# The tail of a two-block convolution kernel: squares and sign tables moved to other engines, linear sums moved behind the spectrum product, the last split done in halves

## The chip, the cores and the metric

The kernel runs on one core of a Trainium2 chip. The metric is the time of one execution on the device in microseconds, lower is better. The five engines of a core (TensorE for matmuls, VectorE, ScalarE, GpSimd, and SyncE, which here issues transfers) each run a queue of their own in order, and hand work to each other through semaphores. Matmul results land in PSUM, which has eight banks of 512 fp32 columns; everything else lies in SBUF, 128 partitions wide.

## The reference, cut to what matters

`x` is 4 images of 96 channels, 32 x 32. Two blocks are added to it in turn, each on the group-normalised value.

```python
x = x + _L0_conv_ref(_gn(x), ...)   # 8 experts, top 2 per pixel: LayerNorm, 1x1, depthwise 3x3, GELU, 1x1
x = x + _L1_conv_ref(_gn(x), ...)   # the block that the tail of the kernel computes
```

The second block is what the change touches:

```python
x1 = _c1x1(x, conv1_w)                                  # 96 -> 24 channels: x_0, x_05, x_1, eight each
Fre = _frft2d(x_05.astype(C64), angle)
mag, pha = (jnp.abs(Fre), jnp.angle(Fre))
mag_out = _c1x1(_c3x3(mag * mask1, mag_s_w, mag_s_b) * mask1 + _c1x1(mag * mask2, mag_f_w, mag_f_b) * mask2, mag_w, mag_b)
pha_out = _c1x1(pha, pha_w, pha_b)
Fre_out = jax.lax.complex(mag_out * jnp.cos(pha_out), mag_out * jnp.sin(pha_out))
ifrft = jnp.abs(_frft2d(Fre_out, -angle))
fre = jnp.fft.rfft2(x_1)
fm, fp = (jnp.abs(fre), jnp.angle(fre))
mo = _c1x1(fm, conv_1_w, conv_1_b)
po = _c1x1(fp, conv_1_w, conv_1_b)
x_1o = jnp.fft.irfft2(jax.lax.complex(mo * jnp.cos(po), mo * jnp.sin(po)), s=(H, W))
x_0o = _c1x1(x_0, conv_0_w, conv_0_b)
return _c1x1(jnp.concatenate([x_0o, ifrft, x_1o], axis=1), conv2_w)
```

## The kernel before, in words

The first block takes most of the span: the pixels are sorted by expert into 71 tiles of 128, and a loop gathers, multiplies and scatters one tile after the other. The change doesn't touch it. When it has ended, the tail begins. It is one straight line of code for each engine, and the order in which an engine works is the order in which its part is written out by hand; there is no planner.

The tail, step by step. The two experts' outputs are weighted and added, turned by TensorE and added to `x`. Group norm gives `gn`. TensorE multiplies it by the first 1x1 (`u`), then by the transform matrices along both axes. ScalarE copies the result out of PSUM as `re` and `im` (`z_copied`), each 128 partitions by 512 columns in fp32: both spectra side by side.

Then magnitude and phase. GpSimd squares `re` and `im` (L641, L642) and adds the squares (`mag2`, L644); ScalarE takes the square root (L833); GpSimd multiplies the magnitude by the inner and the outer mask (L649, L651), and TensorE does the 3x3 convolution of the inner part. Meanwhile VectorE works out the angle: absolute values `ax` and `ay` (L1541, L1542), the larger of the two (L1543) and the smaller (L1544), the reciprocal (L1545), the ratio (L1546), which ScalarE turns into an arctangent (L835). VectorE then makes a table of "y over x" (L1547) and two sign tables (L1548: pi where `re` is negative; L1549: -2 where `im` is negative), and from L1551 to L1555 brings the arctangent into the right quadrant. The result is the phase (`pha_ready`).

TensorE mixes channels with small block matrices: `rmix` (magnitude and phase of the second spectrum, released to ScalarE at L840), `pmix` (phase of the first, read by VectorE at L1568 as `theta`), `mmix` (magnitude of the first). VectorE reduces `theta` to the range of the sine (L1580 to L1584, `angle_ready`) and takes its absolute value (L1586). ScalarE takes sine and cosine and copies the amplitude (L845 to L850). VectorE multiplies the two into `yc` (L1589, L1590).

The third eighth of the channels needs no transform: its weights are folded with the last 1x1 into `fold2`, and `linear(g)`, for eight groups of 512 columns, is one matmul into a PSUM bank given by `LIN_BANK` and one VectorE add into the result (L1573). Each group is released by `lin_ready` and counted in `lin_added`, so that a bank is not written before its last contents have been read. Before the change VectorE adds groups 0 to 3 (`LIN_EARLY` = 4) between `theta` and L1580, and groups 4 to 7 behind `yc`.

TensorE then multiplies `yc` back along one axis (`r`, copied by ScalarE) and the other (`s`). ScalarE squares `s` (L866), VectorE adds the two halves (L1594), ScalarE takes the square root (L870) into `mix`, and copies the second spectrum's result beside it (L868). `mix` is split for the last matmul: ScalarE copies it twice into `mix_parts`, rounded (L873, L874), VectorE writes what the rounding lost (L1597). For each of eight groups of four columns TensorE turns `mix_parts` (`turn_mix`, four transposes, L1224), ScalarE copies the turned group out (L877), TensorE projects it (`project_mix`), VectorE adds it to the result (L1603) and SyncE stores it. Before the change four groups are turned ahead of the first projection, and each projection g is followed by the turning of group g + 4.

`keep_warm(bank, n)` is n matmuls whose result nobody reads, put where TensorE would otherwise wait. Every fp32 matmul shows as two records in the profile.

Of the kernel before, what the change touches and what calls it, by code (L numbers as in the profile page):

```python
# [21 lines left out]
NG = W // GW  # L22
# [130 lines left out]
def program(nc, x, gain, ln_b, w1, dw, bdw, w2, b2, wg, bg, conv1, conv1_t, conv0_t, conv0_b, conv2_t,  # L153
# [6 lines left out]
    with ctx:  # L160
# [10 lines left out]
        def sem(name):  # L171
            return ctx.enter_context(nc.semaphore(name))
# [218 lines left out]
        squared, c1_padded = sem("squared"), sem("c1_padded")  # L391
# [32 lines left out]
        LIN_BANK = (1, 2, 3, 4, 0, 3, 5, 6)  # L424
# [6 lines left out]
        LIN_EARLY = 4  # L431
# [89 lines left out]
        def _(pool):  # L521
# [118 lines left out]
            pool.wait_ge(z_copied, 2)  # L640
            pool.tensor_tensor(re_2, re, re, ALU.mult).then_inc(squared, 1)  # L641
            pool.tensor_tensor(im_2, im, im, ALU.mult).then_inc(squared, 1)  # L642
            pool.wait_ge(squared, 2)
            pool.tensor_tensor(mag2, re_2, im_2, ALU.add).then_inc(mag2_ready, 1)  # L644
            pool.wait_ge(mag_ready, 1)
# [10 lines left out]
        def _(act):  # L656
# [174 lines left out]

            act.wait_ge(mag2_ready, 1)
# [39 lines left out]
            high = mix_parts[:, :, 0:2 * CH].rearrange("p w c -> p c w")  # L872
            act.activation(high, mix, ACT.Copy).then_inc(mix_high, 1)  # L873
            act.activation(mix_parts[:, :, 4 * CH:PARTS].rearrange("p w c -> p c w"), mix, ACT.Copy).then_inc(mix_high, 1)  # L874
# [7 lines left out]
        def _(pe):  # L882
# [3 lines left out]
            def keep_warm(bank, n):  # L886
                for _ in range(n):
                    mm(ps[:, bank, 0:3 * 128], ident, k_sb[:, :])
# [262 lines left out]
            def linear(g):  # L1151
                if g == 5:
                    pe.wait_ge(lin_added, 3)
                mm(ps[0:C, LIN_BANK[g], :], fold2, gn[:, g * 512:(g + 1) * 512]).then_inc(lin_ready, 1)

# [34 lines left out]
            last.then_inc(mmix_ready, 1)  # L1190
            linear(4)
            pe.wait_ge(lin_added, 1)
            keep_warm(1, 5)
            pe.wait_ge(angle_ready, 1)
            linear(5)
            for g in range(6, NG):
                linear(g)
            pe.wait_ge(lin_added, 4)
# [9 lines left out]
            pe.wait_ge(lin_added, NG)  # L1208
# [6 lines left out]

            keep_warm(5, 4)
# [3 lines left out]
            def turn_mix(g):  # L1220
                if g >= 4:
                    pe.wait_ge(mixt_copied, g - 3)
                for i in range(GW):
                    last = pe.transpose(ps[0:PARTS, 4 + g % 4, i * P:(i + 1) * P], mix_f32[:, g * GW + i, :], ident)  # L1224
                last.then_inc(mixt_ready, 1)
# [8 lines left out]
            for g in range(4):  # L1234
                turn_mix(g)
            for g in range(NG):
                project_mix(g)
                if g + 4 < NG:
                    turn_mix(g + 4)
# [3 lines left out]
        def _(dve):  # L1243
# [304 lines left out]
            step(dve.tensor_scalar(ax, re, 0.0, PI, ALU.is_lt, ALU.mult))  # L1548
            step(dve.tensor_scalar(ay, im, 0.0, -2.0, ALU.is_lt, ALU.mult))  # L1549
# [3 lines left out]
            step(dve.tensor_tensor(e1, ax, e1, ALU.subtract))  # L1553
            step(dve.scalar_tensor_tensor(e1, e1, -1.0, e1, ALU.mult, ALU.max))
            dve.scalar_tensor_tensor(mp[:, :, 1, :], ay, 1.0, e1, ALU.add, ALU.mult).then_inc(pha_ready, 1)  # L1555
# [20 lines left out]
            dve.wait_ge(small_copied, 2)  # L1576
            for g in range(LIN_EARLY):
                linear(g)
# [7 lines left out]
            dve.scalar_tensor_tensor(mag2, theta, -1.0, theta, ALU.mult, ALU.max).then_inc(angle_ready, 1)  # L1586
            dve.wait_ge(amp_ready, 1)
# [3 lines left out]
            for g in range(LIN_EARLY, NG):  # L1591
# [4 lines left out]
            dve.wait_ge(mix_high, 1)  # L1596
            dve.tensor_tensor(mix_parts[:, :, 2 * CH:4 * CH], mix.rearrange("p c w -> p w c"), mix_parts[:, :, 0:2 * CH],  # L1597
                              ALU.subtract).then_inc(mix_low, 1)
# [52 lines left out]
```

## Time and profile before

| | us |
|---|---|
| three runs | 548.71, 549.81, 549.51 |
| median of the runs | 549.51 |
| the profiled execution's own time | 545.83 |
| its span, first to last record | 544.0 |
| mean granted TensorE clock, share of full | 0.97 |

| engine | busy us | share of the span |
|---|---|---|
| TensorE (matmul) | 491.7 | 90% |
| VectorE | 388.6 | 71% |
| ScalarE | 206.8 | 38% |
| GpSimd | 213.1 | 39% |

The profile is of one execution. Times in it count from the start of the span; the tail's part from the forward transforms on begins at about 479 us. A duration is the engine's busy time of the instruction, waiting inside it included. The granted clock is a share of 2.4 GHz: 1.00 is 2.4 GHz and 0.50 is 1.2 GHz.

### The profile page before, as it was taken

To read this page: it belongs to the slowest core of one execution; us is meant where nothing else is said; L and a number is where in the kernel's file an instruction comes from. 1 tells how busy PE (TensorE), PEld (TensorE's weight loads), DVE (VectorE), ACT (ScalarE), POOL (GpSimd) and SP (SyncE) were. 2 spreads that over 40 slices of the span, in tenths; PEclk is the share of its full clock that TensorE was granted. 3 is DMA by queue.
4 is the path that set the end of the run, shared out by engine and by line. 5 is a ranking of instruction groups with operands and counts; after the bars stand their busy time and mean duration, and the time that the engine had idled before them with its cause. 6 is when DMAs were issued, how large, how long until landed. Compare 5 with 4: busy or idle time off the path is not lost.

```text
span 544.0 us, 10237 instructions
## 1 busy us (share of the span) xinstructions
PE 491.7 (90%) x2813; PEld 429.3 (79%) x2814; DVE 388.6 (71%) x612; ACT 206.8 (38%) x506; POOL 213.1 (39%) x242
## 2 busy tenths in 40 slices
PE   1987886899999999999999999999999996888786
PEld 0775774699999999999999999999999973475543
DVE  4879999678777777776777677777777724846754
ACT  1477887133333332333332333323333305143144
POOL 0413663234443334443434443334443239864000
PEclk9986998999999999999999999999999997899899
DMA  7701951877786666666666666676677248000003
GB/s 198 216 1 40 196 119 54 212 208 211 204 215 202 202 197 200 199 198 197 200 206 192 193 206 199 200 204 192 199 202 199 76 124 303 1 1 1 0 0 116
DMA packets 57680, 85.43 MB, mean 157 GB/s; under 512 B 8324, under 2 KB 48900, under 8 KB 57430
## 3 DMA queue, kind: packets, MB, share of 16 engines
q1 hardware_dynamic: 48740, 49.05, 32.8%
q0 software_dynamic: 7952, 35.23, 22.1%
q10 hardware_dynamic: 962, 0.83, 0.6%
q8 instruction: 13, 0.21, 0.2%
q14 instruction: 13, 0.11, 0.1%
HBM read 42.84 MB, written 10.13 MB: 97 GB/s over the span
## 4 chain that ended last, share of the span: by engine, by line
PE 73%; DVE 10%; DMA 9%; ACT 4%; issue 2%; SPq 1%; DVEq 0%; POOL 0%; ACTq 0%; POOLq 0%
PE ps L884 67%; DMA hoods<-turn 4%; PE ps L1019 4%; DMA arena<-in_x 2%; DMA arena<-in_w 1%; DMA mixed<-loop_sb,dst_idx 1%; PE ps L1224 1%; DMA tail<-mixed 1%; SPq L485 1%; PE ps L953 1%; DVE hood L1535 1%; DVE tail L1545 1%; ACT tail L797 1%; DVE hood L1573 0%; DVE tail L1583 0%
## 5 line engine op out<-in xcount | busy, mean ns | idle before, releaser
L884 PE MATMUL ps<-wt_parts,hood_parts 128*128 x852 | 184.1, 351 | 2.2 <-DVE hood_parts L1498 2.0
L884 PEld LDWEIGHTS ps<-wt_parts,hood_parts 128*128 128x128 f32 x852 | 142.6, 189 | 4.1 <-issue 3.9
L582 POOL DMA_INDIRECT mixed<-loop_sb,dst_idx x71 | 69.9, 985 | 172.1 <-DVE loop_sb L1488 168.1
L1482 DVE STREAM_TRANSPOSE ps<-hood 128x896 f32<-128x896 f32 x70 | 128.4, 1834 | 7.8 <-issue 2.8
L764 ACT ACTIVATE loop_sb<-ps 128x384 f32<-128x384 f32 x71 | 34.8, 491 | 214.5 <-PE ps L884 214.5
L1492 DVE COPY loop_sb<-ps 128x384 f32<-128x384 f32 x71 | 39.5, 557 | 66.6 <-PE ps L1019 66.5
L884 PEld LDWEIGHTS ps<-w_sb,loop_sb 128*128 128x128 f32 x426 | 58.6, 191 | 19.6 <-issue 1.0
L884 PE MATMUL ps<-wt_high,hood_parts 128*128 x284 | 72.3, 336 | 0.0
L577 POOL DMA_INDIRECT hood<-hoods,src_idx x48 | 47.5, 989 | 38.8 <-DMA hood<-hood 14.8
L884 PE MATMUL ps<-w_sb,loop_sb 128*128 x426 | 57.2, 270 | 0.7 <-DVE loop_sb L1492 0.7
L884 PE MATMUL ps<-wt_whole,loop_sb 128*128 x142 | 57.3, 484 | 0.0
L768 ACT ACTIVATE hood_parts<-ps 128x512 fp32r<-128x512 f32 x71 | 42.5, 598 | 24.7 <-DVE ps L1482 18.2
L1495 DVE TENSOR_TENSOR hood_parts<-ps,hood_parts 128x512 fp32r<-128x512 f32 x71 | 48.4, 682 | 4.3 <-ACT hood_parts L768 4.2
L884 PE MATMUL ps<-k_sb 128*128 128x384 f32 x102 | 40.5, 551 | 12.1 <-DMA k_sb<-in_const 9.8
L884 PEld LDWEIGHTS ps<-wt_high,hood_parts 128*128 128x128 f32 x284 | 51.3, 188 | 0.0
L884 PE MATMUL ps<-whole_parts,hood_parts 128*128 x142 | 47.7, 336 | 0.0
L884 PEld LDWEIGHTS ps<-k_sb 128*128 128x128 f32 x102 | 21.1, 215 | 26.1 <-DMA k_sb<-in_const 9.5
L1019 PE MATMUL ps<-k_sb,loop_sb 128*128 128x128 f32 x213 | 34.9, 273 | 0.0
L1488 DVE TENSOR_TENSOR loop_sb<-ps,b_sb 128x96 f32<-128x96 f32 x71 | 18.1, 255 | 21.6 <-PE ps L884 21.6
L953 PE MATMUL ps<-k_sb,hood 128*128 128x128 f32 x126 | 24.5, 324 | 6.4 <-ACT wt_parts L702 3.8
L1019 PEld LDWEIGHTS ps<-k_sb,loop_sb 128*128 128x128 f32 x213 | 27.5, 140 | 2.6
L1498 DVE TENSOR_TENSOR hood_parts<-ps,hood_parts 128x256 fp32r<-128x256 f32 x71 | 29.5, 415 | 0.0
(254 smaller groups left out, 648.3 us busy)
## 6 DMA issues: line engine op xcount, KB each, us to landing
hood<-hood SPq DMA_DIRECT2D x188, 112.0 KB
hood<-loop_sb SPq DMA_DIRECT2D x92, 112.0 KB
hoods<-turn SPq DMA_DIRECT2D x4, 1164.0 KB, 17.0
tail<-mixed SPq DMA_DIRECT2D x8, 384.0 KB, 5.5
w_sb<-in_w SPq DMA_DIRECT2D x1, 1152.0 KB, 10.7
hood<-in_x SPq DMA_DIRECT2D x1, 1152.0 KB, 7.2
out<-hood SPq DMA_DIRECT2D x6, 192.0 KB, 2.1
mixed<-loop_sb,dst_idx POOLq DMA_INDIRECT x71, 3.2
```

The costliest lines, as they stand in the source:

```text
L577: pool.indirect_dma_start(rows_sb[t % SLOT][:, 0:ROW], None, hoods[:, :], bass.IndirectOffsetOnAxis(ap=src_idx[:, t:t + 1], axis=0)).then_ ...
L582: pool.indirect_dma_start(mixed[:, :], bass.IndirectOffsetOnAxis(ap=dst_idx[:, t:t + 1], axis=0), res[:, t % RING, :], None).then_inc(scat ...
L764: act.activation(hid, ps[:, 4 + s % 2, 0:INNER], ACT.Gelu).then_inc(gelu_ready, 1)
L768: act.activation(hood_r[:, s % 2, 0:KA, :], first_bank, ACT.Copy).then_inc(hood_high, 1)
L884: return pe.matmul(o, lhsT, rhs, start=first, stop=last, **more)
L953: last = pe.matmul(ps[:, a, (k % KA) * 128:(k % KA + 1) * 128], v[:, k, :], ident, start=k % KA == 0, stop=k % KA == KA - 1 or k == KC - 1 ...
L1019: last = pe.transpose(ps[:, 6, j * 128:(j + 1) * 128], hid[:, j * 128:(j + 1) * 128], ident)
L1482: dve.transpose(turned.rearrange("p (k i t) -> p t k i", k=KC, t=QUART), quarters_sb[s % TURN].rearrange("p (t j k) -> p t k j", t=QUART, ...
L1488: dve.tensor_tensor(res[:, (s - 3) % RING, :], ps[:, 7, 0:C], b2_sb[:, bass.ds(e, 1), :].rearrange("p a c -> p (a c)"), ALU.add).then_inc( ...
L1492: dve.tensor_copy(hid_t, ps[:, 6, 0:INNER]).then_inc(hid_copied, 1)
L1495: dve.tensor_tensor(hood_r[:, s % 2, KS:KS + KA, :], turned[:, 0:KA * 128].rearrange("p (k i) -> p k i", i=128), hood_r[:, s % 2, 0:KA, :] ...
L1498: dve.tensor_tensor(hood_r[:, s % 2, KS + KA:2 * KS, :], turned[:, KA * 128:KS * 128].rearrange("p (k i) -> p k i", i=128), hood_r[:, s % ...
```

## The change

Six edits, all in the tail.

- ScalarE takes the two squares; GpSimd keeps the sum of them.
- GpSimd makes the two sign tables, in `re_2` and `im_2`, which the squares no longer need; VectorE waits for them (`signs_ready`) and reads them there.
- VectorE adds two linear groups (`LIN_EARLY` = 2) behind the absolute value at L1586 and the other six behind `yc`.
- TensorE does linear groups 4, 5 and 6 ahead of the `r` matmuls and group 7 behind them, in new banks; `keep_warm` ahead of them moves to bank 0 and in front of group 4, and the waits on `lin_added` move with the banks.
- `mix_parts` is written in two halves of the columns; the transposes of the second half wait for the second half.
- Two groups are turned ahead of the first projection instead of four, and projection g is followed by group g + 2.

```diff
-        LIN_BANK = (1, 2, 3, 4, 0, 3, 5, 6)
+        LIN_BANK = (1, 2, 3, 4, 0, 5, 6, 7)
-        LIN_EARLY = 4
+        LIN_EARLY = 2
...
-            pool.wait_ge(z_copied, 2)
-            pool.tensor_tensor(re_2, re, re, ALU.mult).then_inc(squared, 1)
-            pool.tensor_tensor(im_2, im, im, ALU.mult).then_inc(squared, 1)
-            pool.wait_ge(squared, 2)
+            pool.wait_ge(squared, 1)
             pool.tensor_tensor(mag2, re_2, im_2, ALU.add).then_inc(mag2_ready, 1)
+            pool.wait_ge(mag2_ready, 1)
+            pool.tensor_scalar(re_2, re, 0.0, PI, ALU.is_lt, ALU.mult)
+            pool.tensor_scalar(im_2, im, 0.0, -2.0, ALU.is_lt, ALU.mult).then_inc(signs_ready, 1)
             pool.wait_ge(mag_ready, 1)
...
+            act.wait_ge(z_copied, 2)
+            act.activation(re_2, re, ACT.Square)
+            act.activation(im_2, im, ACT.Square).then_inc(squared, 1)
             act.wait_ge(mag2_ready, 1)
...
-            high = mix_parts[:, :, 0:2 * CH].rearrange("p w c -> p c w")
-            act.activation(high, mix, ACT.Copy).then_inc(mix_high, 1)
-            act.activation(mix_parts[:, :, 4 * CH:PARTS].rearrange("p w c -> p c w"), mix, ACT.Copy).then_inc(mix_high, 1)
+            for h in range(2):
+                at = slice(h * W // 2, (h + 1) * W // 2)
+                v = mix[:, :, at]
+                act.activation(mix_parts[:, at, 0:2 * CH].rearrange("p w c -> p c w"), v, ACT.Copy).then_inc(mix_high, 1)
+                act.activation(mix_parts[:, at, 4 * CH:PARTS].rearrange("p w c -> p c w"), v, ACT.Copy).then_inc(mix_high, 1)
...
             def linear(g):
-                if g == 5:
-                    pe.wait_ge(lin_added, 3)
...
+            keep_warm(0, 5)
             linear(4)
-            pe.wait_ge(lin_added, 1)
-            keep_warm(1, 5)
             pe.wait_ge(angle_ready, 1)
             linear(5)
-            for g in range(6, NG):
-                linear(g)
-            pe.wait_ge(lin_added, 4)
+            linear(6)
+            pe.wait_ge(lin_added, 2)
 
             pe.wait_ge(yc_ready, 1)
...
-            pe.wait_ge(lin_added, NG)
+            linear(7)
+            pe.wait_ge(lin_added, 4)
             pe.wait_ge(r_copied, 1)
...
+            pe.wait_ge(lin_added, NG)
             keep_warm(5, 4)
...
             def turn_mix(g):
+                if g == NG // 2:
+                    pe.wait_ge(mix_high, 4)
+                    pe.wait_ge(mix_low, 2)
...
-            for g in range(4):
+            for g in range(2):
                 turn_mix(g)
             for g in range(NG):
                 project_mix(g)
-                if g + 4 < NG:
-                    turn_mix(g + 4)
+                if g + 2 < NG:
+                    turn_mix(g + 2)
...
             step(dve.tensor_tensor(e2, ay, ax, ALU.is_gt))
-            step(dve.tensor_scalar(ax, re, 0.0, PI, ALU.is_lt, ALU.mult))
-            step(dve.tensor_scalar(ay, im, 0.0, -2.0, ALU.is_lt, ALU.mult))
+            dve.wait_ge(signs_ready, 1)
             dve.wait_ge(atan_ready, 1)
...
-            dve.wait_ge(small_copied, 2)
-            for g in range(LIN_EARLY):
-                linear(g)
             dve.wait_ge(rmix_copied, 1)
...
             dve.scalar_tensor_tensor(mag2, theta, -1.0, theta, ALU.mult, ALU.max).then_inc(angle_ready, 1)
+            dve.wait_ge(small_copied, 2)
+            for g in range(LIN_EARLY):
+                linear(g)
             dve.wait_ge(amp_ready, 1)
...
-            dve.wait_ge(mix_high, 1)
-            dve.tensor_tensor(mix_parts[:, :, 2 * CH:4 * CH], mix.rearrange("p c w -> p w c"), mix_parts[:, :, 0:2 * CH],
-                              ALU.subtract).then_inc(mix_low, 1)
+            for h in range(2):
+                dve.wait_ge(mix_high, 2 * h + 1)
+                at = slice(h * W // 2, (h + 1) * W // 2)
+                dve.tensor_tensor(mix_parts[:, at, 2 * CH:4 * CH], mix[:, :, at].rearrange("p c w -> p w c"), mix_parts[:, at, 0:2 * CH],
+                                  ALU.subtract).then_inc(mix_low, 1)
```

## Rows read from the trace of the kernel before

**Rows 1.** The page's head: the span.

```profile
span 544.0 us, 10237 instructions
```

**Rows 2.** The chain that ended last, tail: start us, us, what.

```profile
498.85 3.27 DVE tail L1545
...
508.06 4.41 PE ps L884 x16
...
513.13 2.72 DVE hood L1573 x4
...
522.87 3.71 PE ps L884 x16
...
530.20 1.10 ACT tail_parts L873
```

**Rows 3.** Timeline from 493 to 499: start us, us, engine, line, operation, tiles, idle before.

```profile
493.60 0.69 DVE L1541 SCALAR_TENSOR_TENSOR tail<-tail 128x512 f32<-128x512 f32 x1 [10.54 <-ACT tail L830]
...
493.64 1.54 POOL L641 TENSOR_TENSOR tail<-tail 128x512 f32<-128x512 f32 x1 [7.81 <-ACT tail L830]
...
494.21 1.53 DVE L1542 SCALAR_TENSOR_TENSOR tail<-tail 128x512 f32<-128x512 f32 x1
...
495.77 1.41 DVE L1543 SCALAR_TENSOR_TENSOR tail<-tail 128x512 f32<-128x512 f32 x1
...
496.71 1.60 POOL L644 TENSOR_TENSOR tail<-tail 128x512 f32<-128x512 f32 x1
...
497.21 1.64 DVE L1544 TENSOR_TENSOR tail<-tail 128x512 f32<-128x512 f32 x1
498.34 0.63 ACT L833 ACTIVATE tail<-tail 128x512 f32<-128x512 f32 x1 [3.47 <-POOL tail L644]
```

**Rows 4.** GpSimd's groups in the tail by form: count, busy us, mean ns, idle before.

```profile
L613 POOL TENSOR_TENSOR tail_rest<-tail_rest 128x256 f32<-128x256 f32 x11 | 8.0, 726 | 0.9
...
L540 POOL TENSOR_TENSOR grstd<-gvar,half 96x4 f32<-96x4 f32 x1 | 1.1, 1051 | 0.9 <-DVE gvar L1270 0.9
```

**Rows 5.** Timeline from 502 to 512.

```profile
502.87 0.63 ACT L835 ACTIVATE tail<-tail 128x512 f32<-128x512 f32 x1 [2.61 <-DVE tail L1546]
...
503.94 0.61 PE L884 MATMUL ps<-tail,tail_rest 128*128 128x128 f32 x4
504.40 0.69 DVE L1551 SCALAR_TENSOR_TENSOR tail<-tail 128x512 f32<-128x512 f32 x1
...
508.06 6.15 PE L884 MATMUL ps<-tail,tail_rest 128*128 128x256 f32 x26 [3.51 <-DVE tail L1555]
...
511.60 0.37 ACT L840 ACTIVATE tail<-ps,tail_rest 128x128 f32<-128x128 f32 x1 [8.09 <-PE ps L884]
```

**Rows 6.** Stretches of 1 us: busy time of each engine, granted clock, DMA share, GB/s.

```profile
508.00:509.00 1.00, 0.94 (x2) 0.83 (x3) 1.00 (x5) 0.00 (x0) 0.00 (x0) 0.50 0.00 0
...
518.00:519.00 1.00, 0.00 (x0) 0.00 (x0) 0.93 (x3) 0.00 (x0) 0.00 (x0) 1.00 0.00 0
```

**Rows 7.** Timeline from 519 to 541.

```profile
519.40 2.81 PE L884 MATMUL ps<-tail,tail_rest 96*96 96x512 f32 x6 [1.97 <-DVEq L1585]
519.44 0.69 DVE L1586 SCALAR_TENSOR_TENSOR tail<-tail 128x512 f32<-128x512 f32 x1 [0.15 <-DVE tail L1584]
...
521.43 0.69 DVE L1589 TENSOR_TENSOR tail<-tail 128x512 f32<-128x512 f32 x1 [1.30 <-ACT tail L850]
...
526.40 2.74 PE L884 MATMUL ps<-tail,tail_rest 128*128 128x512 f32 x8
...
528.98 2.74 PE L884 MATMUL ps<-k_sb 128*128 128x384 f32 x8
...
532.49 1.91 PE L1224 MATMUL ps<-k_sb,tail_parts 128*48 128x128 f32 x16 [0.77 <-ACT tail_parts L874]
...
538.23 0.59 ACT L877 ACTIVATE tail_parts<-ps 48x512 fp32r<-48x512 f32 x1 [0.36 <-PE ps L1224]
...
539.84 1.27 DVE L1603 TENSOR_TENSOR tail<-tail,ps 96x512 f32<-96x512 f32 x2
```

More of the change, by code:

```diff
@@ L390, in program @@
         shift_ready, gn_shared = sem("shift_ready"), sem("gn_shared")
-        squared, c1_padded = sem("squared"), sem("c1_padded")
+        squared, c1_padded, signs_ready = sem("squared"), sem("c1_padded"), sem("signs_ready")
         masked, conv_ready, comb_ready, pmix_ready, rmix_ready, mmix_ready = (
@@ L1552, in _ @@
             step(dve.scalar_tensor_tensor(e1, e1, -1.0, e1, ALU.mult, ALU.max))
-            step(dve.tensor_tensor(e1, ax, e1, ALU.subtract))
+            step(dve.tensor_tensor(e1, re_2, e1, ALU.subtract))
             step(dve.scalar_tensor_tensor(e1, e1, -1.0, e1, ALU.mult, ALU.max))
-            dve.scalar_tensor_tensor(mp[:, :, 1, :], ay, 1.0, e1, ALU.add, ALU.mult).then_inc(pha_ready, 1)
+            dve.scalar_tensor_tensor(mp[:, :, 1, :], im_2, 1.0, e1, ALU.add, ALU.mult).then_inc(pha_ready, 1)
             dve.wait_ge(conv_ready, 1)
```

## The prediction

> **What bounds the kernel now.** I first read the page's head for the span and then the chain that ended last, because the change touches only the tail and an edit there is worth what it takes off that chain [rows 1, 2]. The chain shows that from the end of the forward transforms (493.6 us) to the last add one engine at a time carries the end: VectorE through the angle of the spectrum (including the long reciprocal), TensorE through the mixing matmuls, VectorE through four linear sums and the range reduction, TensorE through the inverse transforms, ScalarE through the splitting of `mix`, TensorE through the transposes and projections. TensorE is the busiest engine of the span, but in this tail it is mostly waiting. The timeline then gives the price of each piece, and the windows the granted clock. Three things stand out.
>
> First, VectorE instructions of one size and kind have two prices. L1541, which starts just ahead of GpSimd's first square, takes 0.69 us; L1542, L1543 and L1544, each beside a GpSimd instruction, take 1.53, 1.41 and 1.64 us. GpSimd's own 512-column instructions take about 1.6 us there [rows 3], while 256 columns take 0.73 us on average [rows 4]. One waits for the other in turn.
>
> Second, TensorE is idle from the end of the 3x3 convolution (503.94 + 0.61 = 504.55) until the phase arrives at 508.06, 3.51 us [rows 5]. In that idle time the granted clock falls from 2.4 to 1.2 GHz (0.50 for 508 to 509) [rows 6], so the phase mixing `rmix`, which begins then, runs at half rate: ScalarE is released by it at 511.60 [rows 5].
>
> Third, four `linear` adds (2.72 us) stand in VectorE's queue between `theta` and the range reduction [rows 2], although nothing soon needs them.
>
> **The change, part by part.** *Squares on ScalarE.* Two ScalarE instructions of 128x512 replace two of GpSimd; such an instruction from SBUF takes 0.63 us [rows 3]. From 493.60 both end near 494.8, beside L1541 and L1542. GpSimd now has nothing until its addition, so I give L1542 the uncontended 0.69 and let it end at 494.90 instead of 495.74. The addition runs from about 494.85 to 495.85; L1543 meets it and keeps its 1.42, ending near 496.35. L1544 meets the first of GpSimd's two new sign instructions. GpSimd's `tensor_scalar` has no row in this trace. Per 512 columns I bound it below by the 0.73 of 256 columns taken as if it were the whole price, and above by the 1.60 of the contended addition; I take about 0.7, since it reads one tensor where those rows read two, and L1544 ends near 497.65 instead of 498.85. **Saved: 1.20.** Bounds: 1.79 if L1544 is not blocked (0.69), 0.85 if it costs its 1.64 again, 0 if all three still meet something. The reciprocal I leave at its 3.27 [rows 2]: it reads one tensor, and GpSimd's masks ran beside it before, as the second sign instruction will.
>
> The Trainium skill, in "SBUF — State Buffer", section "Who interferes with whom", says that a VectorE instruction with two SBUF inputs and a GpSimd instruction that reads SBUF share a port by an exclusive lock, so the later one waits for the whole of the other. This speaks against the change's sign tables, which bring two more GpSimd readers; by that rule the first blocks L1544 and the second falls on the one-input reciprocal, which would not be held. The doubled prices of L1542 to L1544 agree with it.
>
> *Sign tables on GpSimd.* The chain before goes from L1546 through three further VectorE steps to L1551 at 504.40. Without the two sign tables L1551 waits only for the arctangent, released by L1546 and done at 502.87 + 0.63 = 503.50 [rows 5], so it starts 0.03 later. **Saved: 504.40 - 503.53 = 0.87.** The sign tables themselves are due some 6 us after they start and so hidden; but they now stand ahead of the masks in GpSimd's queue. Masks began when the root was done, at 498.34 + 0.63 = 498.97 [rows 3]. In the new order: addition done at 495.85, signs done between 497.4 and 499.1, masks started between 498.2 and 499.1, so the convolution ends between 503.8 and 504.55. The phase is ready at 508.06 - 2.07 = 505.99. The cover is therefore 1.4 us at least, and the signs would have to cost over 2.3 us each before they cost anything. A table load ahead of the squares, if one is put there, would use the same cover.
>
> *The clock.* TensorE's idle time ahead of `rmix` shrinks from 3.51 to between 1.4 and 2.2 us. The only other wait of that size in the tail, 1.97 us ahead of the linear matmuls [rows 7], left the clock at 1.00 (518 to 519) [rows 6]. So I take `rmix` at 2.4 GHz. Its eight records of 256 columns took 511.60 - 508.06 = 3.54; sixteen such records at full clock take 3.71 [rows 2], eight 1.85. **Saved: 1.70.** Bounds: 0, if the clock falls as before, and 1.70.
>
> *Six linear sums behind `yc`.* The range reduction moves up by the 2.72 of the four sums. Two sums now follow the absolute value at L1586, at 0.68 each, beside ScalarE's sine, cosine and amplitude. Before, L1589 waited for ScalarE until 521.43, 1.99 after L1586 began at 519.44 [rows 7]; the new VectorE path is 0.69 + 1.36 = 2.05, so hardly later. **Saved: 2.65.** TensorE has `keep_warm`, then three `linear` matmuls at 0.94 in that time (2.81 for three, rows 7), which end before `yc`. The other six sums follow `yc` and end before the next thing that VectorE owes, `s3`; two of them must be done ahead of TensorE's `s` matmul, 3.5 us later.
>
> *The halves and the last `linear`.* I count from the first inverse matmul (522.87 before, Y). The transposes began at Y + 9.62 [rows 7]. They waited for ScalarE's two copies (1.10 each, started at 530.20, rows 2). Halves let the first transposes start after two half copies; I work the copies out at 0.55 each, so about 1.1 us sooner. But TensorE gets there later: inverse matmuls 3.53 (526.40 - 522.87), now `linear(7)` 0.94, then `s` 2.58 (528.98 - 526.40) and `keep_warm` 2.74, together Y + 9.79. ScalarE, itself held some 0.4 by the later `s`, would have the first half ready at about Y + 9.2. So the gain of the halves is hidden behind TensorE's own queue. **Lost: 0.17.**
>
> *Two groups ahead.* Before, the first four groups' transposes (1.91 us, rows 7) ran ahead of the first projection; after, two. A projection plus a group of transposes is 0.95 either way, so the sum of TensorE's work stays. At the front the first add comes 0.6 earlier, which nobody waits for. At the back the last projection now follows its own transposes through ScalarE's copy (0.59, rows 7) instead of standing ready. Walking it through, projection 0 starts 1.27 after the transposes, the pace is 0.95 to projection 6, and the last add ends about 8.8 after the start instead of 8.6 (539.84 + 1.27 - 532.49, rows 7). **Lost: 0.17.** The output transfers leave more evenly; I count nothing for that (bounds 0 to 0.3).
>
> **Sum.** 1.20 + 0.87 + 1.70 + 2.65 - 0.17 - 0.17 = 6.08 us. Against the profiled execution (545.83, span 544.0) that is 539.75; the runs' median is 549.51, 3.7 above it, in a place that the profile doesn't show, and I carry the difference over unchanged: **543.4 us**.
>
> **Rivals.** *The clock still falls.* For it: it did fall in this very place, and what is left of the idle time may be enough. Against: the 1.97 us wait without a fall. Then 1.70 is gone: 4.38, **545.1**. *GpSimd goes on holding VectorE*: the sign instructions are slower than I think, or the addition meets two VectorE instructions; the 1.20 goes to nothing: **544.6**, and with the clock too 546.3. *The shorter lead gives time back:* from projection g-2 to projection g go 0.40 + 0.55 + 0.13 + 0.59, some 1.7 us, against a pace of two groups of 1.9; if hand-overs cost 0.3 more than I think, each pair of groups loses 0.1, and if ScalarE's half copies are still in the way, up to 1 us in all: **544.4**. *Slow signs, the other side:* a comparison on GpSimd may be far from an addition. Its power of four columns takes 1.05 us [rows 4]. From 2.3 us each they hold the masks and so the convolution; from about 5.3 each the convolution ends at 512.1, where `rmix`, at full clock, makes up no more than what the other parts save (4.0), and the kernel is slower; at 7 us each by 3.4: **552.9**. The addition's 1.6 speaks against it.
>
> The Trainium skill, in "GPSIMD Engine Reference", section 3.1, gives 12 cycles an element for code that branches on data; worked out as an estimate, 512 columns at its 1.2 GHz are 5.1 us an instruction, which would put the result within 0.2% of before. No row here shows a comparison on GpSimd; its section 4.1 puts one-input work near line rate, which would make it under 0.6.
>
> **How the numbers follow.** About 0.2% (1.1 us) is what a measurement of this kernel can tell from no change. Chances: my sum 0.50; the clock falls 0.24; GpSimd goes on holding VectorE 0.12 (half of it with the clock); lead gives back 0.08; slow signs 0.06, half of that slower. Only the slow signs leave the faster side, and something unseen of equal size may too: faster 0.92, same 0.05, slower 0.03. Low end: L1544 free (0.6) and even transfers (0.3), 542.5, with half a microsecond for the scatter of the runs (548.71 to 549.81): 541.9. High end: clock and port both lost, 546.3, with the same scatter: 546.8.
>
> **What would show it.** After: L1542 at 0.69 and L1544 under 1.3; L1551 within 0.1 of the arctangent's end; the sign instructions under 1 us; clock 1.00 through `rmix`, ScalarE released by it about 1.9 after the phase; the range reduction right behind `theta`; no gap between `keep_warm` and the first transpose; the first add earlier against the first transpose, the last one not. I am wrong if the convolution comes to end behind the phase, if the clock falls, or if a new wait stands before a projection.

## The result, and the profile after

The changed kernel took 541.78 us (median of four runs, 540.83 to 542.47) against 549.27 for the kernel before (four runs, 548.71 to 549.81): a ratio of 0.9862, 95% interval 0.9841 to 0.9884, 7.5 us faster. The forecast was 543.4 with a range of 541.9 to 546.8, so the result lies just below the range. Timed again beside the kernel before in a later set of runs (e5 below), the ratio was 0.9924 (0.9897 to 0.9952), 543.95 against 547.88, some 4 us. The two intervals do not meet; how far the difference between them can be traced is part of what follows. The profiled execution of the changed kernel has a span of 540.7, against 544.0 [rows 1], 3.3 less.

From here on times are also counted from the end of ScalarE's last copy of the transform (L829 after, L830 before; its start plus its duration). That takes out everything ahead of that point. From that point to the end of the span the changed kernel took 46.05 us in its first profile, where the kernel before took 50.44.

First the chain that ended last, of the changed kernel (start us, us, what).

```profile
495.31 0.53 ACT tail L834
...
495.91 1.26 POOL tail L641
...
497.26 2.25 POOL tail L643
499.51 1.90 POOLq L160
501.41 0.83 POOL tail_rest L649 x2
502.24 1.15 POOL tail L651
...
503.52 8.07 PE ps L889 x48
...
511.62 0.62 DVE tail L1573 x2
...
519.38 9.71 PE ps L889 x34
529.09 0.45 PE ps L1230 x4
```

Where VectorE's reciprocal stood before [rows 2], the chain now goes through GpSimd: sum of squares, two sign tables, masks, and then the convolution. The four linear sums (2.72 in rows 2) are gone from it. At the end it goes straight from TensorE's idle matmuls into the transposes, without a wait for ScalarE's split.

The timeline of the same stretch (VectorE's lines have moved: L1548 was L1542, L1549 was L1543, L1550 was L1544, L1553 was L1547, L1556 was L1551):

```profile
495.29 0.68 DVE L1548 SCALAR_TENSOR_TENSOR tail<-tail 128x512 f32<-128x512 f32 x1
...
495.91 1.26 POOL L641 TENSOR_TENSOR tail<-tail 128x512 f32<-128x512 f32 x1 [9.85 <-ACT tail L834]
496.01 1.71 DVE L1549 SCALAR_TENSOR_TENSOR tail<-tail 128x512 f32<-128x512 f32 x1
...
497.26 2.25 POOL L643 TENSOR_SCALAR tail<-tail 128x512 f32<-128x512 f32 x1
...
497.75 0.98 DVE L1550 TENSOR_TENSOR tail<-tail 128x512 f32<-128x512 f32 x1
...
498.66 3.34 DVE L1551 RECIPROCAL tail<-tail 128x512 f32<-128x512 f32 x1
499.50 1.91 POOL L644 TENSOR_SCALAR tail<-tail 128x512 f32<-128x512 f32 x1
...
502.21 1.17 POOL L651 TENSOR_TENSOR tail<-tail,tail_rest 128x256 f32<-128x256 f32 x1
502.72 1.21 DVE L1553 TENSOR_TENSOR tail<-tail 128x512 f32<-128x512 f32 x1
502.83 0.63 ACT L838 ACTIVATE tail<-tail 128x512 f32<-128x512 f32 x1 [3.69 <-DVE tail L1552]
...
503.52 2.60 PE L889 MATMUL ps<-tail_rest 128*128 128x128 f32 x12 [2.57 <-POOL tail L651]
503.96 0.69 DVE L1556 SCALAR_TENSOR_TENSOR tail<-tail 128x512 f32<-128x512 f32 x1
```

For comparison, the reciprocal, the last mask, the start of the convolution and the table of "y over x" in the kernel before, whose copy of the transform ends at 493.56:

```profile
498.78 3.34 DVE L1545 RECIPROCAL tail<-tail 128x512 f32<-128x512 f32 x1
499.87 0.72 POOL L651 TENSOR_TENSOR tail<-tail,tail_rest 128x256 f32<-128x256 f32 x1
500.74 1.58 PE L884 MATMUL ps<-tail_rest 128*128 128x128 f32 x12 [0.87 <-POOL tail L651]
502.76 0.68 DVE L1547 TENSOR_TENSOR tail<-tail 128x512 f32<-128x512 f32 x1
```

L1548 is down to 0.68 as forecast, L1550 to 0.98. But the two sign tables take 2.25 and 1.91 where the forecast had 0.7 each. The masks behind them end 8.73 us after the copy of the transform (502.21 + 1.17 - 494.65), against 7.03 in the kernel before (499.87 + 0.72 - 493.56). TensorE stands idle for 2.57 ahead of the convolution, against 0.87. And the last mask (L651) now runs beside L1553, which takes 1.21 where it took 0.68 before (L1547 there), so that L1556 waits for L1553 and not for the arctangent.

The granted clock of the changed kernel in that stretch (each line: the stretch and its length; busy us of TensorE, its weight loads, VectorE, ScalarE and GpSimd; then the granted clock, the DMA share and GB/s):

```profile
503.00:504.00 1.00, 0.47 (x4) 0.51 (x4) 0.96 (x2) 0.46 (x1) 0.38 (x1) 0.93 0.00 0
504.00:505.00 1.00, 1.00 (x6) 1.00 (x6) 0.97 (x2) 0.00 (x0) 0.00 (x0) 0.50 0.08 16
...
508.00:509.00 1.00, 1.00 (x10) 0.99 (x9) 0.00 (x0) 0.00 (x0) 0.00 (x0) 1.00 0.00 0
```

It fell here too, only now under the convolution (0.50) instead of under the phase mixing, which runs at 1.00 again.

### The profile page after: what moved, and what is told of

The parts are those of the page before. It is cut to its first block, busy times and chain, and to the rows that moved or that the text cites. A ratio compares the mean times of both kernels' runs of the same rounds, so it can differ in the third digit from the quotient of the medians.

```text
span 540.7 us, 10241 instructions
## 1 busy us (share of the span) xinstructions
PE 492.1 (91%) x2813; PEld 429.9 (80%) x2814; DVE 387.0 (72%) x611; ACT 208.4 (39%) x510; POOL 213.6 (40%) x242
## 3 DMA queue, kind: packets, MB, share of 16 engines
q1 hardware_dynamic: 48740, 49.05, 33.1%
## 4 chain that ended last, share of the span: by engine, by line
PE 75%; DVE 11%; DMA 4%; issue 4%; ACT 3%; POOL 1%; SPq 1%; POOLq 0%; ACTq 0%; DVEq 0%
PE ps L889 69%; PE ps L1024 4%; DVE arena L1389 2%; DMA arena<-in_x 1%; DVE hood L1312 1%; DMA arena<-in_w 1%; DMA tail<-mixed 1%; DVE stats L1263 1%; DVE hood L1541 1%; DMA mixed<-loop_sb,dst_idx 1%; PE ps L1230 1%; PE ps L958 1%; POOL tail L643 0%; DVE tail L1585 0%; POOLq L160 0%
## 5 line engine op out<-in xcount | busy, mean ns | idle before, releaser
L1501 DVE TENSOR_TENSOR hood_parts<-ps,hood_parts 128x512 fp32r<-128x512 f32 x71 | 48.4, 681 | 4.3 <-ACT hood_parts L768 4.0
L577 POOL DMA_INDIRECT loop_sb<-hoods,src_idx x23 | 22.8, 989 | 17.2 <-DMA hood<-loop_sb 11.5
```

The costliest lines, as they stand in the source:

```text
L577: pool.indirect_dma_start(rows_sb[t % SLOT][:, 0:ROW], None, hoods[:, :], bass.IndirectOffsetOnAxis(ap=src_idx[:, t:t + 1], axis=0)).then_ ...
L1501: dve.tensor_tensor(hood_r[:, s % 2, KS:KS + KA, :], turned[:, 0:KA * 128].rearrange("p (k i) -> p k i", i=128), hood_r[:, s % 2, 0:KA, :] ...
```

## The experiments

Twelve runs. Each trace gives the same landmarks, in us after the copy of the transform (start or end of the instruction named, less the end of that copy):

| | phase ready | `rmix` released | sine starts | `yc` ready | first transpose | last add | end |
|---|---|---|---|---|---|---|---|
| before | 14.44 | 18.04 | 25.82 | 29.16 | 38.93 | 47.55 | 50.44 |
| before again (e1) | 14.42 | 16.51 | 24.29 | 27.64 | 37.38 | 46.00 | 49.05 |
| changed | 12.91 | 16.08 | 21.23 | 24.58 | 34.28 | 43.22 | 46.05 |
| changed again (e5) | 12.91 | 15.00 | 20.16 | 23.50 | 33.20 | 42.14 | 44.96 |
| warm ahead of the convolution (e3) | 12.90 | 14.99 | 20.14 | 23.50 | 33.19 | 42.13 | 45.34 |
| masks first (e4) | 12.62 | 16.40 | 21.55 | 24.90 | 34.60 | 43.54 | 46.25 |
| masks first, warm (e6) | 12.62 | 14.71 | 19.86 | 23.21 | 32.90 | 41.85 | 44.92 |
| linear sums alone (e7) | 14.43 | 18.20 | 23.35 | 26.69 | 37.01 | 45.64 | 48.59 |
| price of a sign table (e2) | 12.96 | 15.05 | 20.20 | 23.55 | 33.25 | 42.18 | 44.98 |
| four ahead (e8) | 12.91 | 14.99 | 20.15 | 23.50 | 33.19 | 41.81 | 44.79 |
| signs on VectorE (e9) | 12.94 | 16.63 | 21.86 | 25.20 | 34.91 | 43.81 | 46.57 |
| halves alone (e10) | 14.43 | 16.52 | 24.31 | 27.65 | 36.50 | 45.12 | 48.05 |
| warm, lead, three idle (e11) | 12.62 | 14.71 | 19.86 | 23.21 | 32.62 | 41.22 | 44.05 |
| last linear behind `s` (e12) | 12.63 | 14.72 | 19.87 | 23.22 | 32.22 | 40.81 | 43.72 |

Where the same kernel was profiled twice, the steps between landmarks repeat to 0.03 us, but for two: from the phase to the release of `rmix` (3.60 and 2.09 before, 3.17 and 2.09 changed), in which the clock fell or did not, and from the last add to the end (2.89 and 3.05 before).

**e1, the kernel before once more.** No edit.

> The kernel before, unchanged, profiled once more. Its first profiled execution took 545.83 us, the median of its runs is 549.27. Theory 1 (the difference of 3.4 us lies in the tail, where TensorE's clock falls more or less often from one execution to the next): this one is near 549 and from the copy of the transform to the end it takes about 53.8 us, against 50.4 in the first profile. Theory 2 (it lies ahead of the tail): the tail again takes 50.4, and the stretch before 493.6 is longer by about 3.4.

It took 546.9 us. The tail took 49.05, not 50.4 and not 53.8: neither theory whole. The clock stayed up in the same wait in which it had fallen before, and that is worth 1.5 us; and the copy of the transform ended at 496.05 instead of 493.56. Stretches of 1 us of this run:

```profile
508.00:509.00 1.00, 0.00 (x0) 0.00 (x0) 0.97 (x2) 0.00 (x0) 0.00 (x0) 1.00 0.00 0
509.00:510.00 1.00, 0.00 (x0) 0.00 (x0) 0.93 (x3) 0.00 (x0) 0.00 (x0) 1.00 0.00 0
510.00:511.00 1.00, 0.47 (x2) 0.45 (x3) 1.00 (x4) 0.00 (x0) 0.00 (x0) 1.00 0.00 0
511.00:512.00 1.00, 1.00 (x7) 0.87 (x6) 0.93 (x3) 0.00 (x0) 0.00 (x0) 1.00 0.00 0
```

TensorE is as idle as in the first profile, 3.50 us, and the clock is 1.00 throughout. So the fall that the prediction gave to the change as 1.70 is a matter of chance in the kernel before.

**e2, the price of a sign table.** Four instructions into a free buffer while VectorE is idle:

```diff
+            pool.tensor_tensor(mag2, probe[0], probe[1], ALU.add).then_inc(priced, 1)
+            pool.tensor_scalar(mag2, probe[0], 0.0, PI, ALU.is_lt, ALU.mult).then_inc(priced, 1)
+            pool.tensor_scalar(mag2, probe[0], 0.5, PI, ALU.add, ALU.mult).then_inc(priced, 1)
+            pool.tensor_scalar(mag2, probe[0], PI, None, ALU.mult).then_inc(priced, 1)
```

> Four extra GpSimd instructions of 128x512 on constants, while VectorE is idle and GpSimd would wait: an addition of two tensors, a sign table (compare, then multiply), an add-then-multiply, a single multiply. Theory A (the compare on GpSimd is slow by itself): the addition takes about 1.0 us, the sign table about 1.9, and the add-then-multiply shows whether the compare or the second operation costs. Theory B (the sign tables were slow because VectorE held the port): alone the sign table takes 0.7 or less. The time stays that of the changed kernel.

GpSimd's timeline of that run, the four lines in the order of the diff and then the kernel's own two sign tables:

```profile
486.63 1.26 POOL L642 TENSOR_TENSOR tail<-tail_rest 128x512 f32<-128x512 f32 x1
487.98 1.96 POOL L644 TENSOR_SCALAR tail<-tail_rest 128x512 f32<-128x512 f32 x1
490.02 0.62 POOL L646 TENSOR_SCALAR tail<-tail_rest 128x512 f32<-128x512 f32 x1
490.72 1.50 POOL L648 TENSOR_SCALAR tail<-tail_rest 128x512 f32<-128x512 f32 x1
...
497.10 2.25 POOL L653 TENSOR_SCALAR tail<-tail 128x512 f32<-128x512 f32 x1
499.32 1.92 POOL L654 TENSOR_SCALAR tail<-tail 128x512 f32<-128x512 f32 x1
```

A sign table costs 1.96 alone, so it is slow by itself; beside VectorE the kernel's first one takes 0.29 more and the second nothing. Theory A holds for the sign table (it had 1.9); the addition took 1.26 and not 1.0. An add and a multiply in one instruction take 0.62, so a second operation alone does not make an instruction slow. Why a single multiply takes 1.50 these runs do not show.

**e3, warm ahead of the convolution.**

```diff
-            keep_warm(7, 4)
+            keep_warm(7, 9)
             pe.wait_ge(kron_ready, 4 * FCH + 2)
```

> The changed kernel with nine instead of four idle matmuls ahead of the convolution, so that TensorE does not stand idle while the masks are late. Theory A (the late masks cost mainly through the clock, which falls in the wait of 2.57 us): the convolution runs at 2.4 GHz, 3.8 us instead of 5.4, and ends near the phase; the time falls by about 1.4, to 540.4. Rival (the clock does not matter here, the masks are late by themselves): no change, 541.8.

By the landmarks `rmix` is released at 14.99 instead of 16.08, 1.1 less. By the runs the time is 544.1 (ratio to before 0.9906, 0.9868 to 0.9943), which says nothing, as the same kernel without the edit took 543.95 in e5 and released `rmix` at 15.00. In an execution in which the clock stays up there is nothing to gain. Whether the idle matmuls remove the loss where there is one, a single profile without a fall does not show: three profiles of the same wait without them (e2, e5, e8) had no fall either.

**e4, masks first.** The sign tables go behind the masks in GpSimd's queue, and VectorE waits for each just ahead of its use:

```diff
-            pool.wait_ge(mag2_ready, 1)
-            pool.tensor_scalar(re_2, re, 0.0, PI, ALU.is_lt, ALU.mult)
-            pool.tensor_scalar(im_2, im, 0.0, -2.0, ALU.is_lt, ALU.mult).then_inc(signs_ready, 1)
...
             pool.tensor_tensor(mout, mp[:, 0:FCH, 0, :], cst(MASK_OUT).unsqueeze(1).to_broadcast([128, FCH, P]),
                                ALU.mult).then_inc(masked, 1)
+            pool.tensor_scalar(re_2, re, 0.0, PI, ALU.is_lt, ALU.mult).then_inc(signs_ready, 1)
+            pool.tensor_scalar(im_2, im, 0.0, -2.0, ALU.is_lt, ALU.mult).then_inc(signs_ready, 1)
...
```

> The changed kernel with the masks ahead of the sign tables on GpSimd, the sign tables each waited for just ahead of its use. Theory A: the convolution starts about 3.3 us earlier and ends about 504, the phase comes at the same time or 0.3 earlier, but TensorE is then idle for over 3 us, the clock falls and the phase mixing takes 3.5 instead of 1.75: about the same time as the changed kernel, 541.5 to 542. Rival (the order on GpSimd is the whole loss): 1.4 to 1.7 faster, about 540.2.

543.54 us (0.9911, 0.9876 to 0.9946). The phase came 0.29 earlier, TensorE idled 2.81 ahead of `rmix`, the clock fell in the profiled execution, and `rmix` was released 3.78 after the phase. The runs, within 1.9 us either way, cannot tell theory A from its rival; the profile goes with theory A: the last add came at 43.54, against 43.22 and 42.14 in the two profiles of the changed kernel. What the earlier order gains apart from the clock is the 0.29.

**e5, the changed kernel again.** No edit.

> The changed kernel, unchanged, timed beside the kernel before on one chip. The traces so far give the tail of the changed kernel 45.0 to 46.1 us and that of the kernel before 49.1 to 50.4, a difference of 4.1 to 4.4; the medians of the first timing differ by 7.5. Theory 1 (the rest of the 7.5 is scatter of the expert loop and of the start, which the change does not touch): 4 to 5 us faster here. Rival (something outside the tail became faster): 7 to 8 faster again.

543.95 against 547.88; 0.9924. Theory 1. The rows of ScalarE's GELU, one for each tile of the expert loop, show where executions differ ahead of the tail: the first and last start of 71, of before, of the changed kernel, of e1, of e5 and of e12.

```profile
L764 ACT ACTIVATE loop_sb<-ps x71: 490/490/512, 106.0 to 442.7; 128x384 f32<-128x384 f32 x71
```

```profile
L764 ACT ACTIVATE loop_sb<-ps x71: 490/490/512, 105.2 to 443.7; 128x384 f32<-128x384 f32 x71
```

```profile
L764 ACT ACTIVATE loop_sb<-ps x71: 490/490/512, 106.1 to 445.5; 128x384 f32<-128x384 f32 x71
```

```profile
L764 ACT ACTIVATE loop_sb<-ps x71: 490/490/512, 106.9 to 444.4; 128x384 f32<-128x384 f32 x71
```

```profile
L763 ACT ACTIVATE loop_sb<-ps x71: 491/491/510, 105.8 to 446.7; 128x384 f32<-128x384 f32 x71
```

The loop, in which these kernels do not differ, took 336.7, 338.5, 339.4, 337.5 and 340.9 us. That is 4 us of scatter, as much as the change is worth.

**e6, masks first and warm.** As e4, with four idle matmuls ahead of the wait for the phase:

```diff
+            keep_warm(7, 4)
             pe.wait_ge(pha_ready, 1)
```

> Masks ahead of the sign tables as in the earlier run, and four idle matmuls between the convolution and the phase. Theory A (the wait ahead of the phase mixing lets the clock fall, and this is all that the earlier order lost): the clock stays at 1.00, the phase mixing takes 1.8, and the tail takes about 44.4 us in every execution, against 45.0 to 46.1. Rival: the idle matmuls end behind the phase and hold it up, 45 or more.

`rmix` was released 2.09 after the phase, as in the other profiles at full clock (I had reckoned 1.8, without the hand-overs), and the last add came at 41.85; 543.67 us (0.9916, 0.9885 to 0.9946). In this one profile the first theory holds for the clock; the tail, 44.92, was 0.5 longer than forecast.

**e7, the linear sums alone.** The kernel before with `LIN_EARLY` = 2, the new banks and the new places of the linear matmuls and sums, as in the diff of the change.

> The kernel before with the move of the linear sums alone. From theta to the sine the time falls from 6.28 to 3.65 us, from the sine to yc it stays, and the last linear matmul holds up the square of s by about 0.5, of which idle matmuls hide nothing here, as the splitting is not halved: the transposes come about 0.5 later after yc. Tail 2.1 shorter than before with the same clock: 47.0 (no fall) to 48.4 (fall). Rival (the moved sums stand in the way of something else): less than 1.5.

546.02 us (0.9972, 0.9949 to 0.9995). Theta to the sine took 3.65, `yc` to the first transpose 10.32 instead of 9.77: both as expected. The tail, 48.59 with the clock fallen, is 1.85 shorter than the 50.44 of before (2.1 expected, 48.4).

**e8, four ahead again.**

```diff
-            for g in range(2):
+            for g in range(4):
                 turn_mix(g)
             for g in range(NG):
                 project_mix(g)
-                if g + 2 < NG:
-                    turn_mix(g + 2)
+                if g + 4 < NG:
+                    turn_mix(g + 4)
```

> The changed kernel with four groups turned ahead of the first projection again. Theory (the shorter lead costs at the end, because the last projection waits for its own transposes): from the first transpose to the last add 8.6 instead of 8.95 us. Rival (the lead does not matter, or the halves need it, as the copies of the second half are still in the way): 8.9 or more.

8.62 from the first transpose to the last add, against 8.94. The halves don't need the shorter lead.

**e9, the sign tables back on VectorE.** VectorE makes them behind its third step, as before, and GpSimd none:

```diff
-            pool.wait_ge(mag2_ready, 1)
-            pool.tensor_scalar(re_2, re, 0.0, PI, ALU.is_lt, ALU.mult)
-            pool.tensor_scalar(im_2, im, 0.0, -2.0, ALU.is_lt, ALU.mult).then_inc(signs_ready, 1)
...
-            dve.wait_ge(signs_ready, 1)
+            step(dve.tensor_scalar(ax, re, 0.0, PI, ALU.is_lt, ALU.mult))
+            step(dve.tensor_scalar(ay, im, 0.0, -2.0, ALU.is_lt, ALU.mult))
             dve.wait_ge(atan_ready, 1)
```

> The changed kernel with the two sign tables back on VectorE, all else as changed. Theory A (on GpSimd they cost as much as they save): the masks end 5.2 us after the copy of the transform instead of 8.7, the third step of VectorE behind the reciprocal is no longer held up by a mask, and the phase comes at 12.9, as in the changed kernel (12.91), although VectorE does two instructions more. Rival (the sign tables on GpSimd save their 0.87): the phase at 13.5 or later.

The phase came at 12.94, against 12.91. VectorE's timeline:

```profile
499.14 3.35 DVE L1548 RECIPROCAL tail<-tail 128x512 f32<-128x512 f32 x1
502.52 0.69 DVE L1549 TENSOR_TENSOR tail<-tail 128x512 f32<-128x512 f32 x1
503.13 0.69 DVE L1550 TENSOR_TENSOR tail<-tail 128x512 f32<-128x512 f32 x1
503.85 0.43 DVE L1551 TENSOR_SCALAR tail<-tail 128x512 f32<-128x512 f32 x1
504.31 0.43 DVE L1552 TENSOR_SCALAR tail<-tail 128x512 f32<-128x512 f32 x1
504.77 0.69 DVE L1554 SCALAR_TENSOR_TENSOR tail<-tail 128x512 f32<-128x512 f32 x1
```

The two tables cost 0.92 there, and the reciprocal starts 3.71 after the copy of the transform instead of 4.01, the step behind it is not stretched. Moving them to GpSimd gained 0.03. In this profile the clock fell ahead of `rmix`, after 3.11 us without work for TensorE: released 3.69 after the phase.

**e10, the halves alone.** The kernel before with `mix_parts` written in halves, as in the diff, four groups ahead.

> The kernel before with the splitting in halves alone. Theory (in the full change the halves are hidden because the last linear matmul came into TensorE's queue): here that matmul is not in the way, and the first transpose comes 9.1 us after yc instead of 9.77. Rival (the halves gain nothing in any case): 9.7.

The first transpose came 8.85 after `yc`, against 9.74 in e1 with the same clock: 0.89 gained (0.67 expected), with the last linear matmul out of the way. The four idle matmuls are still there, and the transposes follow them without a wait, 0.1 after the first half is ready:

```profile
529.06 2.74 PE L886 MATMUL ps<-k_sb 128*128 128x384 f32 x8
...
530.95 0.60 DVE L1604 TENSOR_TENSOR tail_parts<-tail,tail_parts 128x256 fp32r<-128x256 f32 x1 [1.16 <-ACT tail_parts L875]
...
531.65 1.91 PE L1229 MATMUL ps<-k_sb,tail_parts 128*48 128x128 f32 x16
```

**e11 and e12, two versions made of these parts.** e11 is e6 with four groups ahead (e8) and

```diff
-            keep_warm(5, 4)
+            keep_warm(5, 3)
             pe.wait_ge(mix_high, 2)
```

> The changed kernel with the masks first, four idle matmuls ahead of the phase mixing, four groups turned ahead, and three instead of four idle matmuls ahead of the transposes. By the parts measured: first transpose about 9.3 after yc instead of 9.7, last add 0.3 sooner after it; last add about 41.1 after the copy of the transform instead of 42.1, tail about 44.1; 1 us faster than the changed kernel (543.9 on this measure), 543. Rival (TensorE's clock falls in the transposes without the fourth idle matmul): last add at 42 or later.

541.66 us, 0.9872 (0.9834 to 0.9911) against 548.56 for before, timed beside it; first transpose 9.41 after `yc`, 0.28 sooner with one idle matmul less, and last add at 41.22. In e12 the last linear group gets out of the way of `s`:

```diff
-            linear(7)
             pe.wait_ge(lin_added, 4)
...
-            pe.wait_ge(lin_added, NG)
-            keep_warm(5, 4)
+            linear(7)
+            pe.wait_ge(lin_added, 6)
+            keep_warm(5, 1)
+            pe.wait_ge(lin_added, NG)
             pe.wait_ge(mix_high, 2)
...
-            for g in range(LIN_EARLY, NG):
+            for g in range(LIN_EARLY, NG - 1):
                 linear(g)
...
             dve.tensor_tensor(s3, s2[:, 0, :], s2[:, 1, :], ALU.add).then_inc(s3_ready, 1)
+            linear(NG - 1)
```

> As the run before, but the last linear group goes behind the s matmuls on TensorE and behind the sum of the squares on VectorE, with one idle matmul ahead of the transposes. Theory (the last linear matmul holds up the square of s by 0.5): the square starts 5.96 after yc instead of 6.45, the first transpose 8.8, the last add about 40.6 after the copy of the transform, tail 43.5. Rival (the add of the last group holds up something on VectorE): no gain over the run before.

539.95 us (539.69 to 542.39), 0.9838 (0.9803 to 0.9873): the lowest median of all. ScalarE's square of `s` starts 5.96 after `yc`, the first transpose comes 9.0 after it (0.2 later than forecast), the last add at 40.81. Between e12 and e11 the intervals overlap; what separates them is the landmarks, 0.41.

## Why the prediction was right or wrong

The direction was right, the time lay 0.1 us below the range. That it lay so near is luck: by the landmarks the change is worth some 4 us and not the 6.1 forecast, while the first timing showed 7.5. Three steps failed.

**"the runs' median is 549.51, 3.7 above it ... I carry the difference over unchanged."** This is the step that put the result outside. Over three later sets of runs the kernel before had medians of 548.75, 547.88 and 548.56, with single runs from 544.68 to 551.98. The changed kernel's four runs of the first timing, 541.78, lie 2.2 below its median in e5. The range allowed half a microsecond for scatter, taken from three runs that lay close together. The loop alone varied by 4 us between profiles. By the tails the change is worth 4.1 us (49.05 to 44.96, both at full clock in this stretch) to 4.4 (50.44 to 46.05, both with one fall), and e5's difference of 3.9 agrees. That the further 3.6 of the first timing are scatter of loop and start is what the profiles and e5 speak for; the executions of the first timing of the kernel before have no traces here beyond the one, so for them it is not shown.

**"The clock ... Saved: 1.70."** Mis-sized as an effect of the change. With the clock up in both (e1, e5), `rmix` is released 2.09 after the phase before and after, so the term is 0; between the first two profiles, with one fall each, it is 0.43 (3.60 to 3.17). The prediction asked what the shorter wait ahead of `rmix` does to the clock. It did not ask the same of the wait ahead of the convolution, which grew from 0.87 to 2.57. Ahead of `rmix` the clock fell after 3.50 or 3.51 us of idle time in two profiles of four (before and e7; not e1, e10), and after 2.81 (e4) and 3.11 (e9) in the one profile of each; ahead of the convolution, after 2.56 to 2.62, in one of four (the changed kernel; not e2, e5, e8). Where idle matmuls fill the wait (e3, e6, e11, e12) it did not fall in any, which is four profiles and no proof. "The clock still falls" was given 0.24 and a price of 1.70; it fell in another place, with a price of 1.1 (16.08 against 15.00).

**"I take about 0.7" for a sign table, and with it "Saved: 0.87".** Measured 2.25 and 1.91, 1.96 alone (e2), and saved 0.03: with the signs left on VectorE the phase comes just as early (e9). What moving them saves on VectorE goes in two places: the first table stretches L1550 to 0.98 (0.69 in e9), and the late mask stretches L1553 to 1.21. The mean of 2.08 is also close to the 2.3 at which I had the cover end: with the clock up TensorE still waits 0.28 for the phase behind the convolution (e2, e5, e8), but when the clock falls, the convolution ends behind the phase. The phase came 1.53 earlier and not 2.07, and by e9 all of the 1.5 is due to the squares on ScalarE.

The 1.20 for the squares came out, in part by luck: the reciprocal began 498.66 - 494.65 = 4.01 after the copy, against 498.78 - 493.56 = 5.22 before, 1.21 sooner. But GpSimd's addition took 1.26 where the sum had 1.0, and L1549 beside it 1.71 where the sum had 1.42; L1550 took 0.98 where it had 1.30 (497.65 - 496.35). The two errors cancel.

The rule of the Trainium skill that speaks of the shared port ("SBUF — State Buffer", "Who interferes with whom") agrees with L1549, which ends 0.55 after GpSimd's addition, with L1553, which ends 0.55 after the last mask, and with the reciprocal, which is not held. It does not agree with L1550: beside a sign table of 2.25 it took 0.98, 0.3 more than alone, where the rule has it wait for the whole. The Trainium skill's figure of 12 cycles an element for data-dependent branching ("GPSIMD Engine Reference", section 3.1; an estimate of 5.1 us) is far above the 1.96 measured. The Trainium skill's "near line rate" for one-input work (the same page, section 4.1) fits the add-and-multiply, 0.62, and neither the compare nor the single multiply.

The rest held. The linear sums: 6.28 (theta to sine) fell to 3.65, 2.63 for 2.65, and the two sums in front of `yc` cost nothing. The halves: "hidden behind TensorE's own queue", with 0.17 lost; the first transpose came 9.70 after `yc` instead of 9.74 to 9.77, so 0.05 gained. In the changed kernel the halves in fact gain 0.62 (10.32 in e7, with the linear matmul and without the halves, against 9.70), and the linear matmul moved behind `r` costs 0.55 to 0.58 of that (10.32 against 9.74 to 9.77). That the linear matmul is the cover is shown by e10 (8.85 without it in the way), and that the fourth idle matmul hides another 0.28 by e11 (9.41). Two ahead: 0.17 lost in the forecast, 0.32 measured on the last add (8.94 against 8.62 in e8). By the end of the span 0.17 is left of it (44.96 in e5, 44.79 in e8), but what follows the last add takes 2.71 to 3.21 us from profile to profile, so the 0.17 shows little. The start is as forecast, with projection 6 following at the pace and the last one waiting for ScalarE:

```profile
536.02 0.59 ACT L882 ACTIVATE tail_parts<-ps 48x512 fp32r<-48x512 f32 x1 [0.36 <-PE ps L1230]
536.43 1.44 DVE L1610 TENSOR_TENSOR tail<-tail,ps 96x512 f32<-96x512 f32 x2 [0.27 <-PE ps L889]
...
536.67 0.47 PE L889 MATMUL ps<-tail_parts 48*96 48x512 f32 x1 [0.28 <-ACT tail_parts L882]
```

By stage, e1 against e5, both with the clock up: phase 1.51, sums 2.62, transposes and the rest -0.04; together 4.09. The sum without its clock term was 4.38. That the two lie 0.3 apart is partly luck: the phase gave 0.56 less than forecast, the transposes and the rest 0.30 more.

## What to carry to other kernels

Before an operation moves to another engine, price that very operation there, not its neighbour: a compare cost GpSimd three times an add-and-multiply, and it stood ahead of work that others waited for. What is put into a queue should go behind what is due first; here that was worth 0.29 (e4, e6). And a gain of one per cent is read from landmarks inside the trace, since the untouched nine tenths of the kernel scatter by as much; a few runs that lie close together don't bound that.

## What the runs showed of the hardware

GpSimd, 128x512 in fp32 with VectorE idle: an addition of two tensors 1.26 us, a compare then multiply 1.96, an add then multiply 0.62, and, with no reason that these runs give, a single multiply 1.50, more than twice the instruction that does two operations. A VectorE instruction that read two SBUF tensors ended 0.55 us after a GpSimd instruction of two tensors that it met (L1549, L1553). It did not wait for the end of a sign table: started 0.49 us into one it took 0.98 (L1550), and started 1.07 us into one it took the 0.68 that it takes alone (e4's L1552 at 504.33, beside the table that runs from 503.26 to 505.17). TensorE's granted clock fell to 0.50 after idle stretches of 2.57 (the changed kernel), 2.81 (e4), 3.11 (e9), 3.50 (e7) and 3.51 us (before), and stayed at 1.00 after others of 2.56 (e5, e8), 2.62 (e2) and 3.50 (e1, e10). Between 2.56 and 3.51 us the length of the idle stretch did not decide it in these profiles, so a fall there is a chance and not a price.
